# A macaron layer on one core: a third bank for transposed scores, sums moved up, a reordered start and products of zeros

**Trace summary.** The page is one execution under the profiler, slowest core; times in us unless marked ns, Lnnn a source line. Parts: engine busy times, 40 slices in busy tenths (PEclk is TensorE's granted clock), DMA queues, the critical chain, the costliest instruction groups (busy, mean ns, idle before and its releaser), DMA issues.

```text
span 597.0 us, 14897 instructions
## 1 busy us (share of the span) xinstructions
PE 542.6 (91%) x4144; PEld 331.1 (55%) x4144; DVE 504.1 (84%) x2219; ACT 366.2 (61%) x708; POOL 241.4 (40%) x495
## 2 busy tenths in 40 slices
PE   1999999999976989999999989899988899999996
PEld 1888888888842223323333333333323289898896
DVE  4799999998888899898989999898982278888876
ACT  3555557656422677676776777677656665565662
POOL 2116644775446445444444544444342311111100
PEclk9999999999977699999999999999987899999999
DMA  8600111141360111211121112111000000000001
GB/s 237 134 2 17 39 53 53 35 125 53 84 129 27 48 42 53 56 48 37 57 55 39 43 54 55 29 54 29 2 3 2 2 1 19 19 18 18 18 19 36
DMA packets 24963, 27.46 MB, mean 46 GB/s; under 512 B 6224, under 2 KB 20560, under 8 KB 24784
## 3 DMA queue, kind: packets, MB, share of 16 engines
q1 hardware_dynamic: 22544, 25.78, 16.4%
q10 hardware_dynamic: 2368, 1.12, 0.7%
HBM read 18.10 MB, written 8.39 MB: 44 GB/s over the span
## 4 chain that ended last, share of the span: by engine, by line
PE 51%; DVE 24%; issue 10%; ACT 6%; POOL 3%; DVEq 0%; POOLq 0%; ACTq 0%
PE bank L364 14%; DVE bank L992 13%; PE bank L519 7%; PE bank L462 5%; PE bank L346 5%; DVE row_max L992 4%; PE bank L348 4%; PE bank L347 4%; ACT prob L743 3%; PE bank L454 3%; PE bank L325 2%; DVE acc L911 2%; PE bank L529 2%; PE bank L539 1%; DVE x L911 1%
## 5 line engine op out<-in xcount | busy, mean ns | idle before, releaser
L992 DVE CUSTOM_DVE_ANT_0 bank<-bank,mask 128x512 f32<-128x512 f32 (+3 forms) x512 | 234.9, 524 | 20.4 <-PE bank L454 19.4
L743 ACT ACTIVATE prob<-bank 128x512 f32<-128x512 f32 x320 | 182.3, 601 | 84.6 <-PE bank L462 77.3
L1144 POOL TENSOR_SCALAR_AFFINE_SELECT prob<-prob 128x256 f32<-128x256 f32 x256 | 99.7, 407 | 142.1 <-ACT prob L743 141.9
L454 PE MATMUL bank<-kst,qst 61*128 61x512 bf16 (+3 forms) x512 | 123.8, 315 | 16.3 <-DVE row_max L992 11.2
L462 PE MATMUL bank<-qst,kst 64*128 64x512 bf16 (+3 forms) x512 | 124.5, 312 | 8.8 <-ACT prob L743 7.8
L911 DVE SCALAR_TENSOR_TENSOR acc<-bank,weight,acc 128x128 f32<-128x128 f32 x384 | 111.4, 344 | 16.3 <-PE bank L364 13.5
L364 PEld LDWEIGHTS bank<-w,hidden 128*128 128x128 f32 x768 | 100.3, 192 | 9.9 <-issue 2.2
L662 ACT ACTIVATE hidden<-bank,b 128x512 f32<-128x512 f32 x96 | 66.3, 690 | 62.0 <-PE bank L348 61.9
L364 PE MATMUL bank<-w,hidden 128*128 128x128 f32 x768 | 102.8, 277 | 0.4 <-DVE acc L911 0.4
L462 PEld LDWEIGHTS bank<-qst,kst 64*128 64x128 bf16 x512 | 40.9, 94 | 108.7 <-ACT prob L743 73.6
L519 PE MATMUL bank<-prob,v_win 128*9 128x512 f32 (+3 forms) x1024 | 96.6, 452 | 1.2 <-issue 0.2
(11 more groups left out here) (101 smaller groups left out, 697.9 us busy)
## 6 DMA issues: line engine op xcount, KB each, us to landing
qk_parts_dram<-qk_parts SPq DMA_DIRECT2D x48, 128.0 KB, 2.3
qst<-qk_parts_dram SPq DMA_DIRECT2D x64, 64.0 KB
kst<-qk_parts_dram SPq DMA_DIRECT2D x32, 96.0 KB
kst<-qk_parts_dram SPq DMA_DIRECT2D x32, 64.0 KB
qst<-qk_parts_dram SPq DMA_DIRECT2D x64, 32.0 KB
out<-x SPq DMA_DIRECT2D x8, 256.0 KB, 2.3
kst<-qk_parts_dram SPq DMA_DIRECT2D x32, 32.0 KB
x<-in_x SPq DMA_DIRECT2D x2, 256.0 KB, 4.7
```

The lines of the kernel that those rows point to most:

```text
L454: yield nc.tensor.matmul(sm[S_USES[k]][:, col:col + width], qst[par][rows, h, i * P:(i + 1) * P], kst[par][rows, h, 0:width], start=True, ...
L743: nc.scalar.activation(prob[t % 2][:, k * T:(k + 1) * T], st[k % 2][:, :], ACT.Exp, scale=SCALE).then_inc(st_taken, 1)
L992: last = nc.vector.tensor_tensor_reduce(out=scores, in0=scores, in1=mask[:, T - width:T], scale=1.0, scalar=NEG, op0=ALU.add, op1=ALU.max, ...
L1144: nc.gpsimd.affine_select(out=out, in_=out, compare_op=ALU.is_ge, fill=0.0, base=0, pattern=pattern, channel_multiplier=-1).then_inc(causa ...
```

**Timings so far.**

- median of 3 runs: 595.47 us (593.78 to 599.01)
- profiled execution: 598.71 us, span 597.0 us
- TensorE (PE) busy: 542.6 us, 91%
- VectorE (DVE) busy: 504.1 us, 84%
- ScalarE (ACT) busy: 366.2 us, 61%
- GpSimd (POOL) busy: 241.4 us, 40%
- mean granted clock of TensorE: 0.966

**Reference program.**

```python
# B, T, D = 8, 512, 128; H = 16 heads of 8 channels; 8 experts, top 2
x = x + 0.5 * ffn(layernorm(x), W_gate, b_gate, W1, b1, W2, b2)
x = x + attn(layernorm(x), Wqkv, Wo)
x = x + 0.5 * ffn(layernorm(x), W_gate, b_gate, W1, b1, W2, b2)

def ffn(x):                       # every expert runs on every token, w is 0 for all but two
    w = top2(x @ W_gate + b_gate)                      # raw scores as weights
    h = relu(einsum('nd,edh->neh', x, W1) + b1)
    return einsum('ned,ne->nd', einsum('neh,ehd->ned', h, W2) + b2, w)

def attn(x):                      # rotary positions, causal softmax
    q, k, v = split(x @ Wqkv.T);  q, k = rotary(q), rotary(k)
    a = softmax(where(causal, q @ k.T / sqrt(8), -inf))
    return (a @ v) @ Wo.T
```

**Modification.** In attention, transposed scores use three PSUM banks (0, 1, 5) in place of two; the transposed maxima, which had bank 5, now go into the bank of the outputs (6), with waits that keep the two apart. The weighted sums come after banks 1, 3, 5, 7 of the next step in place of 3, 5, 7, 9, the maxima's transpose after bank 5 in place of 3, and the output's transposes and projection move too. Of a pair of score banks the scores' signal comes first. The weighted sums no longer wait for all eight causal selections at once.

At the start, the first normalisation is shared by ScalarE and VectorE, W1 is split for two experts first and for six later, the low part of the first input is made by VectorE in place of GpSimd, the first expert's product comes ahead of the gate's scores, and the preparation of b2 goes to ScalarE and to a place beside the first step. A VectorE memset of bank 4 goes.

Products of zeros (128x128 by 128x512, bf16) are put on TensorE before the first transposes (12), before attention (5), between the first banks of scores, in the first step, and in the last two steps of the last sequence.

```diff
-        MAX_AT = 3
+        ST_USES = (2, 0, 1, 2, 1, 0, 1, 2, 0, 1)
+        ST_SINCE = [next(d for d in range(1, BANKS) if ST_USES[(k - d) % BANKS] == ST_USES[k]) for k in range(BANKS)]
+        ST_FREE = max(ST_SINCE)
+
+        SUMS_AT, MAX_AT, TOKENS_AT, CHANNELS_AT, OUTPUT_AT = (1, 3, 5, 7), 5, (1, 1, 7, 1), 8, 2
...
+        ZEROS_AT = (0, 8, 9)
+        START_ZEROS, ENTRY_ZEROS = 12, 5
...
+            def keep_awake(dst, n=1):
+
+                for _ in range(n):
+                    last = nc.tensor.matmul(dst[:, :], zeros[:, 0:P], zeros[:], start=True, stop=True)
                 return last
...
+            pe.wait_ge(zeros_ready, 1)
+            keep_awake(pa[0], START_ZEROS)
             pe.wait_ge(w_gate_in, N_W_GATE)
             pe.wait_ge(ident_ready, 2)
+            pe.wait_ge(xn_first, 1)
             gate_transposes(0, 0)
             gate(0, 0)
+            pe.wait_ge(w1_parts, 1)
+            first_layer1(0, 0, 0)
             gate_scores(0, 0)
-            pe.wait_ge(w1_parts, 1)
+            pe.wait_ge(w1_parts, 2)
             pe.wait_ge(w2_in_sb, N_W2)
-            pe.wait_ge(b2_step, 4)
-            first_layer1(0, 0, 0)
-            ffn_step(0, 0, 0, True, False)
+            ffn_step(0, 0, 0, True, False, (lambda: None, lambda: None, lambda: None, lambda: pe.wait_ge(b2_step, 3)))
...
-            st, sm, pv, t0, t1 = bank[0:2], (bank[2], bank[3], bank[7]), bank[4], bank[5], bank[6]
+            st, sm, pv, t1 = (bank[0], bank[1], bank[5]), (bank[2], bank[3], bank[7]), bank[4], bank[6]
...
-                st_more, s_more = next(here_products, None), next(ahead_products, None)
+                s_more = next(ahead_products, None)
+                st_more = next(here_products, None)
+                (s_more or s_last).then_inc(s_psum, 1)
                 (st_more or st_last).then_inc(st_psum, 1)
-                (s_more or s_last).then_inc(s_psum, 1)
...
+                if out_of is not None and exists(*out_of):
+                    oh, op, ot = out_of
+                    pe.wait_ge(out_taken, 6 * (2 * oh + op) + ot + (1 if ot == 0 else 2))
                 settled(pe)
-                nc.tensor.transpose(t0[0:MAX_N, 0:P // 2].bitcast(BF16),
+                nc.tensor.transpose(t1[0:MAX_N, 0:P // 2].bitcast(BF16),
...
+                w = 2 * half + par
+                pe.wait_ge(causal, 8 * (STEPS * w + t) + (5, 6, 8, 8)[j])
                 if j == 0:
-                    w = 2 * half + par
-                    pe.wait_ge(causal, 8 * (STEPS * w + t) + 8)
...
-                    if k == (3 if t == 2 else 1) and exists(*out_of):
+                    if t == 2 and k == OUTPUT_AT and exists(*done):
+                        pe.wait_ge(max_sb, step_of(*here) + 1)
+                        output(*done[:2])
+                    if k == MAX_AT and exists(*newest):
+                        max_transpose(*newest, out_of)
+                    if k == TOKENS_AT[t] and exists(*out_of):
+                        if t != 2:
+                            if exists(*here):
+                                pe.wait_ge(max_sb, step_of(*here) + 1)
+                        elif exists(*newest):
+                            pe.wait_ge(max_sb, step_of(*newest) + 1)
                         to_tokens(*out_of)
...
+                    if k in SUMS_AT and exists(*behind):
+                        weighted(*behind, SUMS_AT.index(k))
...
+            keep_awake(pa[0], ENTRY_ZEROS)
             pe.wait_ge(ffn[0]["taken"], E * B + 2)
...
                 s_bank(0, 0, t, k)
+                if n not in (V_AT, *ROTATE_AT):
+                    keep_awake(st[0])
...
+            def gate_and_zeros(k):
+                if k == 5:
+                    gate(1, 0)
+                if k in ZEROS_AT:
+                    keep_awake(sm[0])
...
+            act.wait_ge(ffn[0]["shift"], 1)
+            for c in range(C // 2):
+                last = nc.scalar.activation(ln_f["xn"][:, c, :], x[:, c, :], ACT.Identity,
+                                            bias=ln_f["shift"][:, c:c + 1], scale=ln_f["rstd"][:, c:c + 1])
...
-            nc.scalar.copy(w1["hi"][:], w1_raw).then_inc(w1_hi, 1)
-            take_xt(0, 0, 0)
+            nc.scalar.copy(w1["hi"][:, 0:2, :], w1_raw[:, 0:2, :]).then_inc(w1_hi, 1)
...
-                    if k == MAX_AT + 1 and exists(*newest):
+                    if k == MAX_AT - 1 and exists(*newest):
                         take_max(*newest)
...
+                    if k == SUMS_AT[-1] + 1 and exists(*behind):
+                        take_weighted(*behind)
...
-                if exists(*behind):
-                    take_weighted(*behind)
...
-                    if k == 0 and t == 2 and exists(*done):
-                        add_output(*done[:2])
...
+                    if k == OUTPUT_AT and t == 2 and exists(*done):
+                        add_output(*done[:2])
+                    if k == TOKENS_AT[t] and exists(*out_of):
                         normalised(*out_of)
...
-            nc.vector.memset(bank[4][:, :], 0.0).then_inc(set_up, 1)
```

More of the change, by code:

```diff
@@ L83, in build @@
         half_bg = sb("half_bg", [P, E])
+        zeros = sb("zeros", [P, T], BF16)
         def norm_buffers(n):
@@ L129, in build @@
         x_first, x_second, x_rest = sem("x_first"), sem("x_second"), sem("x_rest")
+        xn_first = sem("xn_first")
         w_gate_in, w1_in_sb, w2_in_sb, w_attn_in = sem("w_gate_in"), sem("w1_in"), sem("w2_in"), sem("w_attn_in")
@@ L134, in build @@
         set_up = sem("set_up")
-        ident_ready, half_bias = sem("ident_ready"), sem("half_bias")
+        ident_ready, half_bias, zeros_ready = sem("ident_ready"), sem("half_bias"), sem("zeros_ready")
         padded = sem("padded")
@@ L184, in build @@
         MAX_N = PARTS * HG * C
-        SET_UPS = 3
+        SET_UPS = 2
+        ZEROS_AT = (0, 8, 9)
+        START_ZEROS, ENTRY_ZEROS = 12, 5
         def settled(eng):
@@ L204, in exists, with step_of @@
             return not isinstance(half, int) or 0 <= 2 * half + par < B
+        def step_of(half, par, t):
+            return STEPS * (2 * half + par) + t
         def row_tile(t):
@@ L326, in transposes @@
                 return last
+            def keep_awake(dst, n=1):
+                for _ in range(n):
+                    last = nc.tensor.matmul(dst[:, :], zeros[:, 0:P], zeros[:], start=True, stop=True)
+                return last
             def gate_transposes(f, g):
@@ L461, in st_products @@
                     h, rows = HG * (t % 2) + 2 * pair + hh, slice(row_tile(t), row_tile(t) + TILE)
-                    yield nc.tensor.matmul(st[k % 2][:, col:col + width], kst[par][rows, h, j * P:(j + 1) * P],
+                    yield nc.tensor.matmul(st[ST_USES[k]][:, col:col + width], kst[par][rows, h, j * P:(j + 1) * P],
                                            qst[par][rows, h, j * P:T], start=True, stop=True)
@@ L475, in st_waits @@
                     pe.wait_ge(max_in[par][t], (half + 1) * MAX_LOADS)
-                pe.wait_ge(st_taken, SEQ_BANKS * (2 * half + par) + BANKS * t + k + 1)
+                n = SEQ_BANKS * (2 * half + par) + BANKS * t + k
+                pe.wait_ge(st_taken, n + 1 + ST_FREE - ST_SINCE[k])
             def s_bank(*at):
@@ L496, in both_banks, with max_transpose @@
                 s_last = next(ahead_products)
-                st_more, s_more = next(here_products, None), next(ahead_products, None)
+                s_more = next(ahead_products, None)
+                st_more = next(here_products, None)
+                (s_more or s_last).then_inc(s_psum, 1)
                 (st_more or st_last).then_inc(st_psum, 1)
-                (s_more or s_last).then_inc(s_psum, 1)
-            def max_transpose(half, par, t):
-                step = STEPS * (2 * half + par) + t
+            def max_transpose(half, par, t, out_of=None):
+                step = step_of(half, par, t)
                 pe.wait_ge(max_split, step + 3)
                 pe.wait_ge(max_sb, step)
+                if out_of is not None and exists(*out_of):
+                    oh, op, ot = out_of
+                    pe.wait_ge(out_taken, 6 * (2 * oh + op) + ot + (1 if ot == 0 else 2))
                 settled(pe)
-                nc.tensor.transpose(t0[0:MAX_N, 0:P // 2].bitcast(BF16),
+                nc.tensor.transpose(t1[0:MAX_N, 0:P // 2].bitcast(BF16),
                                     max_parts[:, t % 2].rearrange("p a n -> p (a n)"), ident_bf[:]).then_inc(max_psum, 1)
             def weighted(half, par, t, j):
+                w = 2 * half + par
+                pe.wait_ge(causal, 8 * (STEPS * w + t) + (5, 6, 8, 8)[j])
                 if j == 0:
-                    w = 2 * half + par
-                    pe.wait_ge(causal, 8 * (STEPS * w + t) + 8)
                     pe.wait_ge(pv_taken, STEPS * w + t + 1)
@@ L546, in slot @@
                 here, newest = (half, par, t), moved(half, par, t, MAX_STEP)
```

(106 more changed lines are left out.)

3 lines of the change are left out of this document (removed).

**Outcome.** Faster: a run takes 3.9% less time than it did.

The changed kernel takes 571.69 us (median; 570.24 to 575.13) against 597.22 us before (593.78 to 599.01): the ratio is 0.961, 95% interval 0.957 to 0.966. Its profiled execution took 571.39 us with a span of 568.9 us.

What follows compares the result with a forecast made beforehand. The prediction took VectorE's row maxima to bound the attention loop, most of the time. Loop 12, tail 4, entry 2 and start 3 sum to 21 us off 595.5, about 575 us, range 565 to 587.

Steps and rivals of the forecast that it cites:

- The loop was bound by VectorE's idle time: Attention loop: VectorE's row maxima bound it; idle 2.45 us in 40, about 14 us over 230 us, 12 us won.
- the mutual wait of TensorE and ScalarE: Loop: TensorE held by two score banks ScalarE must empty, ScalarE waits 66.1 us for TensorE; third bank breaks this.
- The moved transposes of the outputs win most of 5.8 us: Loop: moving step 2's token transposes from behind VectorE's matching read removes most of 5.8 us of output waits.
- the larger waits that the prediction saw: From 230 to 470 us: VectorE waited 14.0 us for transposed outputs, 8.2 us of it one wait at the end.
- TensorE at 92% busy prevents more: Loop: TensorE, at 92% busy, keeps the gain from exceeding the 12 us counted.
- The tail gives 4 us through banks and zeros at full clock: Tail of attention: clock 0.84 on average, exponentials fed late; more banks and zeros at full clock give about 4 us.
- The entry gives 2 us through full clock: Entry to attention: clock is 0.50 but VectorE busy 3.80 of 4 us, so full clock wins only about 2 us.
- The start gives 3 us, by the split for the first experts and b2 later: Start: first expert product waits for the b2 chain until 14.53 us; first experts' split and later b2 save about 3 us.
- The way to slower: Loop: maxima share the outputs' bank, VectorE starves 0.3 us in each of 32 steps, about 605 us; chance slower 0.03.

**Why the prediction was right in its total, and where its steps missed.**

**The main cause.** The gain of 25.5 us (597.2 to 571.7 us, or about 22 us against the 593.5 to 593.8 us of the kernel before beside the later runs) is for the most part (16.7 us) two changes of about 8 us each to TensorE's order and to the PSUM banks that it writes. An attention step goes through ten banks of scores, and among them TensorE transposes the row maxima of a later step. From a kernel that had the new start, the products of zeros and the moved outputs but two banks, the old places and a bank of its own for the maxima (590.5 us), setting the transpose of the maxima after bank 5 in place of bank 3 gave 581.9 us; taking that bank as a third one for transposed scores, with the maxima in the outputs' bank, gave 573.8 us; moving the weighted sums up gave 571.7 us, which is within the intervals of the step before. In both changes VectorE gets its scores more in time: its wait for them from 230 to 410 us fell from 9.6 to 5.9 and then to 2.1 us (4.8 us in the changed kernel, whose trace has a fall of the clock there). TensorE works in order, and after bank 3 it mostly reached the transpose before its input was there (16 of 21 started within 0.3 us of GpSimd's last part), after bank 5 never. The waits that the profile puts down to that transpose are small, 0.7 us in those 180 us, so how they add up to 8.6 us is argued and not shown. The order of the score signals and the finer wait for the causal selections were never undone alone; with the start, the zeros and the moved outputs they make the step from before to 590.5 us.

**The loop was bound by VectorE's idle time, about 12 us of it to be won: right in size.** A sequence fell by 1.65 us, from 34.50 to 32.85 us; over the 230 us of loop that the prediction counted (6.7 sequences) that is 11.0 us, of which 8.3 us lie in the five sequences measured and the rest in the stretches beside them. One of the five holds a fall of the clock and took 34.2 us; the other four took 32.3 to 32.8 us. VectorE's idle time fell from 2.45 to 0.73 us in 40.

**The third bank wins that by breaking the mutual wait of TensorE and ScalarE: only half right.** Alone it wins nothing: three banks with the old places took 602.1 us, slower than before, at 36.00 us a sequence. The bank had to be taken from the maxima, and sharing the outputs' bank at the old place cost 14.2 us (590.5 us with the own bank, 604.7 us with the shared one, all else alike). The late transpose of the maxima, which the prediction did not count as a gain, first pays by itself and then makes the shared bank free of waits. Whether the mutual wait eased is left open: from 230 to 410 us the weight loads of the transposed scores waited 54.0 us for ScalarE with two banks and the late transpose, 34.7 us with three, but 47.0 us in the changed kernel, where the sums come earlier, against 47.2 us before.

**The moved transposes of the outputs win most of 5.8 us: not borne out.** The kernel with two banks, the old places and the maxima in their own bank still had those moved, and its sequence was 34.27 us against 34.50 before, 0.23 us a sequence, or 1.5 us over the loop. VectorE's wait for them before was 1.5 us from 230 to 410 us; the larger waits that the prediction saw lay behind that, in the tail.

**TensorE at 92% busy prevents more: not borne out.** TensorE's busy time in 40 us went from 36.95 to 36.62 us while a sequence became 5% shorter. That share is not work alone: the same 512 score products count as 123.8 us of busy time before and as 112.1 us after. The engine with the least idle time now is VectorE, busy for 39.27 of 40 us.

**The tail gives 4 us through banks and zeros at full clock: mis-sized, and half of its reason wrong.** The stretch from the last return of finished tokens to channels in the loop to the second mixture fell by 11.8 us, from 66.8 to 55.0, in part because that return now comes three banks later in its step; from the first exponential of the last sequence it fell by 8.3 us. Zeros have no part in it that a run shows: without them the stretch took 54.6 us. The clock fell in the tail after TensorE had stood: before, for VectorE (0.96 us) and for the early transpose of the maxima (1.24 us; busy 2.71 of 5 us, then a clock of 0.50), and with two banks and the late transpose for ScalarE (busy 2.69 of 5, then 0.56). With neither stop it stayed at 1.00 throughout, with zeros or without.

**The entry gives 2 us through full clock: mis-sized.** It gave 4.9 us (3.6 up to the first exponential, 1.3 behind it). By one trace with zeros and one without, they account for 2.9 us of that. The rest the prediction did not see: the change also moves VectorE's signal that the score banks are free to the head of its program. Before, the first score product waited 2.81 us for VectorE to reach that signal; it began at 168.61 us, and after the change at 163.54 us, 2 us more than the earlier start gives. No run undoes this move alone.

```profile
168.61 0.81 PE L454 MATMUL bank<-kst,qst 61*128 61x512 bf16 x4 [2.81 <-DVEq L1029]
```

**The start gives 3 us, by the split for the first experts and b2 later: right in size.** The first expert product began 4.05 us earlier, at 10.48 us, but ScalarE then stood 2.83 us for the weights of the projections in its order, so that the gate product of the second sequence came 3.1 us earlier. Without the zeros, which the prediction did not count here, it was 2.0 us.

**The way to slower, a shared bank that makes TensorE wait in order, about 605 us: it exists, at another place.** With the transpose after bank 3 the shared bank cost 0.48 us a step (36.19 less 34.27 us over four steps), and the kernels with it took 602.1 us (three banks) and 604.7 us (two). After bank 5 no wait of that transpose for VectorE's reading of the outputs is left in the trace.

So the total of 575 us, against 571.7, is in part luck: the loop and the start came out at their size, but not by the parts named for them, and the tail and the entry gave more than twice their terms. Without the late transpose of the maxima, which the prediction did not count, and with the sums at their old places, the change took 602.1 us, outside its range.

**What to carry to other kernels.**

Where an engine works in order and feeds the bottleneck, look for the instruction whose input comes last, and set it later among those that are ready: here moving one small transpose by two banks was worth 8.6 us with a bank of its own (590.5 to 581.9 us), and 28 us with a shared one (602.1 to 573.8 us). A buffer won by sharing another one is priced together with the wait that the sharing brings at the place where it is used; undoing one of two such parts alone says little about either, so go from one kernel to the other one edit at a time. Before feeding an engine idle work to keep its clock up, look for what made it stop: in the tail removing two stops kept the clock at 1.00, with or without products of zeros.

**What the runs showed of the hardware that was not expected.**

The granted clock that the profile has for the first microseconds is not borne out by the spacing of the products: it is 1.00 from 2 to 8 us of the changed kernel and 0.50 from 10 to 14 us, but the weight loads of the twelve products of zeros in that first stretch stand 0.43 us apart (2.05, 2.48, 2.90, 3.33 us), and products of the same 512 columns stand 0.21 us apart where the clock is 1.00 (four intervals between the five zeros at 162.15 us in 1.24 us less the last one's 0.39). So those first products ran at half the rate. The Trainium skill, "TensorE: Matmul & The Clock Gate", section "Wait — 56ns, not 53.3ns?", has 426.7 ns at 1.2 GHz and 215.7 ns at 2.4 GHz for this spacing; by that the trace agrees, and those first products ran at 1.2 GHz.

Products of zeros between the first score banks held the clock for a while, but not through the whole entry. With them it was 1.00 up to 182 us; without them it had been at 0.50 from 170 to 174 us. It still fell to 0.50 from 184 to 188 us, with TensorE busy for all of these 4 us and for 3.30 of the 4 us before; without zeros that second fall lasted from 184 to 198 us.

Not every fall of the clock follows a long stop of TensorE. In the loop of the changed kernel it was at 0.50 from 347 to 350 us, and in the 4 us before that no wait of TensorE before a product is longer than 0.42 us. What began this fall no run shows.
